# Two transformer layers on one Trainium2 chip: 16 of 74 down projections in three passes over split operands

## The chip, the cores and the metric

The kernel runs on all 8 cores of one Trainium2 chip. Each core does the whole of two layers for its own 1024 tokens (four sequences of 256); no data passes between cores. The metric is the device time in microseconds of the slowest core. Each core has TensorE (matrix products, called PE in the profile, its weight loads PEld), VectorE (DVE), ScalarE (ACT), GpSimd (POOL) and SyncE (SP), which here only issues DMAs. Each engine works through its own queue in order.

## The reference, cut to what matters

All is float32, and the outputs have to agree with a float32 reference:

```
x = layernorm(x + L0_attention(x))       # linear attention with memories, 16 heads
x = layernorm(x + L0_ffn(x))             # 2 shared experts of 256, 8 routed of 256, top 2
x = layernorm(x + L1_attention(x))       # causal softmax attention, 8 heads of 128
x = layernorm(x + L1_ffn(x))             # 1 shared expert of 64, 32 routed of 64, top 8
# one expert: combine[:, e] * ((silu(x @ w1.T) * (x @ w3.T)) @ w2.T), and all are added up
```

All experts are computed for all tokens, and a weight, zero for most, scales each expert's hidden values before the down projection.

## The kernel before, in words

A core's tokens lie as columns (128 features on the partitions), in two groups of 512. The two expert layers over two groups give four expert stretches, in code `PHASES`: (layer 0, group 0), (0, 1), (1, 0), (1, 1). A stretch is cut into tiles of 128 hidden rows: 20 tiles in layer 0 (4 shared, 16 routed), 17 in layer 1 (1 shared, 16 routed with two experts each), so 74 in all.

A tile of an expert stretch goes through these steps, by generator:
- `up` on TensorE: gate projection and up projection, each by `three_pass` (lines 302 to 304): weight and x are both split into a high and a low half of type float32r, and high x high, high x low and low x high are added in PSUM. Each pass moves 512 columns. They go to a ring of 3 PSUM banks (6 in the last stretch), so a later tile's pass waits until VectorE has read the bank.
- `gates` on ScalarE (line 926): tanh of the gate into the hidden tile `hid`. There are 8 slots (`HELD`), and tile n waits until the down projection of tile n - 8 is done.
- `hidden` on VectorE (lines 1285 and 1291, or 1293 in shared experts): (tanh + 1) x gate, then x up.
- `weighting` on GpSimd (line 1384): times the expert's row of weights, which SP broadcasts from DRAM (`row_w`).
- `down` on TensorE (line 714): native float32 product of the down weights and the hidden tile, added in one PSUM bank, `F_ACC`, over all tiles of the stretch. In the trace one such product is two matmul records with two weight loads. The last tile of all is done in two halves of 256 columns (line 703), with its weighting on VectorE (line 1300).

The high half of a split is a ScalarE copy with output type float32r, the low half a subtraction: x on VectorE (`split_lo`, line 990), weight chunks on GpSimd (line 1391) after the ScalarE copy of line 935. The weights come in 22 chunks through two buffers, `raw`. The weight matrices of the second layer's attention are chunks 10 to 12.

Which generator advances next on an engine is written out by hand in a string for each engine (`PE_ORDER`, `ACT_ORDER`, ...): each letter advances one generator by one step. F is the up, tanh, hidden or weighting work of the next tile, E the down projection, W the weight chunks, R the row broadcasts, S the stores of the combine weights, x and y the heads of the first attention for group 0 and 1, b its factors for group 1, C and D the second attention's scores and projections, N the last norms. As each engine is in order, a step that waits holds back all behind it. The strings let the attention of one group run between the experts of the other. Where group 1's first attention runs between tiles of the first stretch, its factors are scaled on ScalarE (line 841), split (847 on ScalarE, 1193 on VectorE) and spread on TensorE (lines 541 and 542); line 855 copies the local part to `y_sb`.

Twenty small products on zeros start TensorE (`WARM`). Then the first attention of both groups fills the time to about 52 us, in which the chain changes between TensorE and VectorE.

Of the kernel before, what the change touches and what calls it, by code (L numbers as in the profile page):

```python
# [67 lines left out]
HELD = 8  # L68
# [28 lines left out]

def phase_of(n):

    i = max(k for k in range(len(PHASES)) if FIRST_TILE[k] <= n)  # L100
    return i, n - FIRST_TILE[i]
# [7 lines left out]
    "WWWWWWWWWWSWRRWRRRRRRWWWSRRRRRRRRWWWWWWWSRRRRRRRRRRRRRRRRSRRRRRRRRRRRRRRRRNN"  # L109
)  # L110
PE_ORDER = (
    "AAAAABaAAMAAaaAAxAABBBxBxxxxxxxxxxBxBbBBBBbxbyxFFFBFBxFFEFEFyFFFEEFFFEFyyFyyyyyyyyFyFFFEEEFFFEyEFFFE"
    "FFFyFFFEFFEEyFFFEFFFEEEFFFEFFFFEFFFCFFEEFFFEFCFFFECCCFFCCCCFFCCFFCCFCCcCFCCcuCCuCCcECCcuCCcuCCcuFCuc"
    "CCFcCCcCuuCcuEcCucuFcuFcuEucEcuFuFFFuEEEFEFFFuEFuEEFFFEEEEEuFFDFFEFFFFDEFEFFDDDFFDDDDFFDDFDDFDDdFDDd"
    "DDdDvDDdvDDvdDvDdvDdvDdvDdvDvdDFdvDDvDdFDdvDvdFFdvEvdEvFFvFFEEEFEFvFFFvEEEEFFFFFFvFFFFFFFFEEEFEFFFFF"
    "FFNEEEEEFFFFFFFFFFEEEFEFEEEEEEEEENN"
)
ACT_ORDER = (
    "AAAAABgaaMmmCmBaBaBWxWWWWnWbnxWnxWFxFnWWxnFFWbFyFbWFFFWFyFFyFFFFyFyFFFFFWFFWFFWFCFWCFFCWFCCCCFcWCccu"
    "cCuccCucFucCucucWcucucucucFuucuuFuFuWFFWuFFuuFFuFFDFFDFDFDDDDFdFDddvFDvddvdDdvdvDvdvvdvdvdvdvdvddvvF"  # L120
    "vFFFvFvFvFFFvFFFFFFFFFNFFFFFNN"
)
DVE_ORDER = (
    "AAAAAAAqAmagmmaAAaAAmBamaaamaBBBarBxxnBxBxBBxBBnxbnbnbxbxFxFFbFbFbFFbFFFFbFFFyFyFyyyFyFFFFFFyFFFFFFy"
    "FFyFFFFFFFFFFFFFFFFCFFCFFFFFFFCFFFCCFCFFFCCFuCCuCCuuCCCuuCuCFCFCuCuCuCCCuCuCCuuCuFCFuFFFFuuFFFFFFFuF"
    "uuFFDFFDFFFFFFFDFFDFDDFFFDDFvDFFDDvvDFDDvDvDvDvDvDDvDDvDvDFvDDvDDvDvvFFvFFvFFFFFFvFFvvFFFFFFFFFFFFFN"
    "FFFNFFFFFFFFFFFFFFFFFFFFNNNNNN"
)
POOL_ORDER = (
    "mmmWWWWWAWnnnWWnWWnWFWFFFWBFFFFFFFFFFFFWWCFFFWFWFWFFFCWCCCCCCFCCCWCCCCCFCFWFCFFWFFDFFFFFFFFDFDDDDDDD"  # L130
    "DDDFDDDDDFFDFFFFFFFFFFFNFFFFFFFFN"
# [9 lines left out]
def build(nc, xT, w_l0, early, late, second, gate, bias0, w_ffn0, w_ffn1, w_dn0, w_dn1, w_l1, out):  # L141
    ctx = ExitStack()
    with ctx:
# [36 lines left out]
        spread_raw, spread = part(late_sb, LATE, "spread")[0:DEN, :], sb("spread", [DEN, (MEMS + 1) * P], F32R)  # L180
        wo0, iota8, router0_sb, router1_sb = (part(late_sb, LATE, n) for n in ("wo", "iota8", "router0", "router1"))
        b_sb, bv_sb, pe_sb = (part(l1_sb, SECOND, n) for n in ("b", "bv", "pe"))
        tri = part(l1_sb, SECOND, "tri").rearrange("p (a b) -> p a b", a=2)
        pe_k, b_k = sb("pe_k", [P, GT]), sb("b_k", [P, 1])
# [4 lines left out]
        mw_sb = sb("mw_sb", [P, MEMS, P])  # L189


        hid = sb("hid", [P, HELD, GT])
        row_w = sb("row_w", [P, ROW_RING, GT])
# [83 lines left out]
        gate_ready, up_ready, th_ready, s_ready = (sem(f"f_{n}") for n in ("gate", "up", "tanh", "silu"))  # L277
        h_ready, w_ready, last_weighted = sem("f_h"), sem("f_weighted"), sem("f_last_weighted")
# [21 lines left out]
        def three_pass(out_, w_hi, w_lo, m_hi, m_lo, start=True, stop=True):  # L300

            nc.tensor.matmul(out_, w_hi, m_hi, start=start, stop=False)  # L302
            nc.tensor.matmul(out_, w_hi, m_lo, start=False, stop=False)  # L303
            return nc.tensor.matmul(out_, w_lo, m_hi, start=False, stop=stop)  # L304
# [32 lines left out]
        def f_bank(n, part):  # L337

            i, t = phase_of(n)
            return F_RINGS[i][(2 * t + part) % len(F_RINGS[i])]  # L340

# [71 lines left out]
        def _(pe):  # L413
# [276 lines left out]
            def down():  # L690
                for n in range(ALL_TILES):
# [7 lines left out]
                    if n == ALL_TILES - 1:  # L699
                        for k in range(2):  # L700
                            c = slice(k * SEQ, (k + 1) * SEQ)
                            pe.wait_ge(last_weighted, k + 1)
                            last = nc.tensor.matmul(F_ACC[:, c], ffn_dn[1][:, t * P:(t + 1) * P], hid[:, n % HELD, c],
# [5 lines left out]
                        continue  # L709
                    if weighted(n):  # L710
# [769 lines left out]
```

## Time and profile before

| | us |
|---|---|
| median of 3 runs | 327.95 (327.37 to 328.25) |
| profiled execution | 327.65 |
| its span, slowest core (core 2) | 325.9 |
| spans of all cores | 323.6 to 325.9 |
| first expert stretch, TensorE | about 53 to 131 |
| last expert stretch, TensorE | about 275 to 318 |

The span is the time from the first to the last instruction of the slowest core. The profile has one row for each instruction of each engine; the views used are the page (busy time by engine and by line), the busy time in stretches, the list of waits, the instructions in order of time, and the chain of work that ended last, which is followed back from the last instruction. The granted TensorE clock was 1.00 of full speed in all stretches until 300 us.

### The profile page before, as it was taken

How to read it: one execution, taken by the hardware profiler on the slowest of the kernel's cores; microseconds unless marked ns; L12 is line 12 of the kernel's file. 1: busy time of each engine (PE TensorE's matmuls, PEld its weight loads, DVE VectorE, ACT ScalarE, POOL GpSimd, SP SyncE). 2: the span in 40 equal slices, each digit the busy share in tenths (PEclk: the TensorE clock that was granted, in tenths of full speed). 3: DMA queues.
4: the chain of work that ended last, by engine and by line, in shares of the span. 5: the costliest groups of instructions: out<-in, count | busy, mean ns of one | idle time of the engine just before them, and what ended most of it. 6: DMA issues, size and time to landing. Idle time of an engine off the chain costs nothing.

```text
span 325.9 us, 5091 instructions; the slowest of 8 cores (323.6 to 325.9 us)
## 1 busy us (share of the span) xinstructions
PE 314.7 (97%) x1540; PEld 234.6 (72%) x1540; DVE 218.7 (67%) x656; ACT 150.8 (46%) x375; POOL 161.6 (50%) x177
## 2 busy tenths in 40 slices
PE   8989989999999999999999999999999999999991
PEld 8766986659676677888887676688888766766650
DVE  1698996875778587565543679868536378867453
ACT  3327275561433246676675342556765533223310
POOL 0013485663755449673653650756435364087441
PEclk9999999999999999999999999999999999999997
DMA  2780332593100931210000000566000000166401
GB/s 65 218 326 3 92 97 74 67 279 93 32 1 4 219 103 33 64 35 0 5 13 1 2 0 9 179 190 151 2 0 0 4 0 2 38 195 212 112 2 32
DMA packets 13151, 24.07 MB, mean 74 GB/s; under 512 B 2036, under 2 KB 3444, under 8 KB 12868
## 3 DMA queue, kind: packets, MB, share of 16 engines
q1 hardware_dynamic: 12708, 23.41, 26.0%
q10 hardware_dynamic: 416, 0.33, 0.3%
q8 instruction: 13, 0.21, 0.3%
q14 instruction: 14, 0.11, 0.1%
HBM read 23.05 MB, written 0.69 MB: 73 GB/s over the span
## 4 chain that ended last, share of the span: by engine, by line
PE 83%; DVE 9%; issue 2%; ACT 2%; DMA 2%; POOL 1%; DVEq 1%; POOLq 0%; ACTq 0%
PE bank L714 16%; PE bank L302 13%; PE bank L304 12%; PE bank L303 12%; PE bank L658 4%; PE bank L622 4%; PE bank L646 3%; PE bank L548 2%; PE bank L738 2%; PE bank L621 2%; PE bank L660 2%; PE bank L486 2%; DMA raw<-in_w_l 2%; DVE hid L1106 1%; PE bank L529 1%
## 5 line engine op out<-in xcount | busy, mean ns | idle before, releaser
L1384 POOL TENSOR_TENSOR hid<-hid,row_w 128x512 f32<-128x512 f32 x63 | 81.8, 1304 | 58.0 <-DVE hid L1291 43.8
L926 ACT ACTIVATE hid<-bank 128x512 f32<-128x512 f32 x74 | 44.2, 597 | 80.9 <-PE bank L304 50.3
L1285 DVE SCALAR_TENSOR_TENSOR hid<-hid,bank 128x512 f32<-128x512 f32 x74 | 50.5, 682 | 36.5 <-ACT hid L926 36.4
L302 PE MATMUL bank<-x_hi,ffn_hi 128*128 128x512 f32 x148 | 70.2, 474 | 0.4 <-DVE hid L1285 0.2
L714 PE MATMUL bank<-hid,ffn_dn 128*128 128x512 f32 x146 | 69.3, 593 | 0.0
L304 PE MATMUL bank<-x_hi,ffn_lo 128*128 128x512 f32 x148 | 58.2, 394 | 0.0
L303 PE MATMUL bank<-x_lo,ffn_hi 128*128 128x512 f32 x148 | 58.0, 392 | 0.0
L1291 DVE TENSOR_TENSOR hid<-bank,hid 128x512 f32<-128x512 f32 x64 | 44.1, 689 | 4.7 <-PE bank L304 3.1
L1372 POOL TENSOR_TENSOR scratch<-scratch 128x128 f32<-128x128 f32 x64 | 31.1, 508 | 23.3 <-DVE scratch L1267 23.3
L302 PEld LDWEIGHTS bank<-x_hi,ffn_hi 128*128 128x128 f32 x148 | 27.9, 188 | 16.6 <-issue 7.8
L714 PEld LDWEIGHTS bank<-hid,ffn_dn 128*128 128x128 f32 x146 | 26.5, 189 | 18.3 <-issue 14.6
L303 PEld LDWEIGHTS bank<-x_lo,ffn_hi 128*128 128x128 f32 x148 | 27.9, 189 | 9.0 <-issue 5.0
L902 ACT ACTIVATE scratch<-scratch 128x128 f32<-128x128 f32 x64 | 28.4, 447 | 12.0 <-DVE scratch L1255 11.9
L304 PEld LDWEIGHTS bank<-x_hi,ffn_lo 128*128 128x128 f32 x148 | 27.8, 188 | 6.4
L1391 POOL TENSOR_TENSOR ffn_lo<-raw,ffn_hi 128x512 fp32r<-128x512 f32 (+1 forms) x19 | 24.2, 1282 | 14.2 <-ACT ffn_hi L935 14.2
L1361 POOL TENSOR_TENSOR scratch<-scratch 128x512 f32<-128x512 f32 x8 | 10.2, 1280 | 30.3 <-ACT scratch L819 30.3
L913 ACT ACTIVATE scratch<-bank 128x384 f32<-128x384 f32 x32 | 15.5, 484 | 11.8 <-PE bank L646 10.2
L1349 POOL TENSOR_TENSOR rstd<-var_eps,half 128x4 f32<-128x4 f32 x8 | 8.1, 1009 | 25.1 <-DVE var_eps L984 25.1
L658 PE MATMUL bank<-scratch 128*128 128x256 f32 x64 | 19.1, 380 | 0.0
L622 PE MATMUL bank<-scratch 128*128 128x256 f32 x64 | 19.1, 380 | 0.0
L1253 DVE CUSTOM_DVE_ANT_0 scratch<-bank,l_sb 128x128 f32<-128x128 f32 x32 | 9.2, 288 | 13.4 <-PE bank L622 13.0
L935 ACT ACTIVATE ffn_hi<-raw 128x512 fp32r<-128x512 f32 (+1 forms) x19 | 11.7, 620 | 11.7 <-DMA raw<-in_w_ffn 6.9
(192 smaller groups left out, 525.6 us busy)
## 6 DMA issues: line engine op xcount, KB each, us to landing
row_w<-cw_dram SPq DMA_DIRECT2D x64, 128.0 KB, 3.2
raw<-in_w_ffn SPq DMA_DIRECT2D x18, 256.0 KB, 2.9
row_w<-cw_dram SPq DMA_DIRECT2D x16, 256.0 KB, 7.7
ffn_dn<-in_w_dn SPq DMA_DIRECT2D x1, 1280.0 KB, 10.7
raw<-in_w_l SPq DMA_DIRECT2D x3, 384.0 KB, 7.9
ffn_dn<-in_w_dn SPq DMA_DIRECT2D x1, 1088.0 KB, 14.9
late_sb<-in_late SPq DMA_DIRECT2D x1, 696.0 KB, 6.6
resid<-in_xT SPq DMA_DIRECT2D x2, 256.0 KB, 4.9
```

Of the source, the lines that this page charges most:

```text
L302: nc.tensor.matmul(out_, w_hi, m_hi, start=start, stop=False)
L303: nc.tensor.matmul(out_, w_hi, m_lo, start=False, stop=False)
L304: return nc.tensor.matmul(out_, w_lo, m_hi, start=False, stop=stop)
L622: nc.tensor.matmul(SCORE[:, P:SC], qT[:, h % 2, o + P:o + SEQ], kT[:, o:o + SEQ], start=True, stop=True)\
L658: nc.tensor.matmul(ATTN[:, o:o + SEQ], vw[:, 2 * qv, c], pT[:, v % 2, 0:SEQ], start=(v == 0), stop=False, skip_group_check=True)
L714: nc.tensor.matmul(F_ACC[:], ffn_dn[PHASES[i][0]][:, t * P:(t + 1) * P], hid[:, n % HELD, :], start=(t == 0), stop=(n == FIRST_TILE[i + 1] ...
L902: last = nc.scalar.activation(prob[:, r, c], prob[:, r, c], ACT.Exp, scale=-1.0, bias=nm[:, r, b:b + 1], accum_out=rs[:, r, b:b + 1])
L926: nc.scalar.activation(hid[:, n % HELD, :], f_bank(n, 0)[:], ACT.Tanh, scale=0.5).then_inc(th_ready, 1)
L1285: nc.vector.scalar_tensor_tensor(out=h, in0=h, scalar=1.0, in1=f_bank(n, 0)[:], op0=ALU.add, op1=ALU.mult).then_inc(s_ready, 1)
L1291: nc.vector.tensor_tensor(h, f_bank(n, 1)[:], h, ALU.mult).then_inc(h_ready, 1)
L1372: last = nc.gpsimd.tensor_tensor(v, v, rr[:, p % HELD_P, b:b + 1].broadcast_to(v.shape), ALU.mult)
L1384: nc.gpsimd.tensor_tensor(h, h, row_w[:, row, :], ALU.mult).then_inc(w_ready, 1)
```

## The change

Down projections of 16 tiles are done in three passes over split operands: in the first stretch tiles 5, 7, ..., 19, in the last tiles 1, 3, ..., 15. The other 58 stay as they were. For this
- the hidden tile, after its weighting, is copied by ScalarE to a high half (new generator `high_halves`, letter H) and VectorE subtracts to get the low half (`low_halves`, letter L). There are two slots for these halves (`HELD_HI`), so the third waits for the down projection of the first;
- the down weights of these tiles are split once in chunks of 512 columns, two for each layer (`down_weights`, letter X, on ScalarE and GpSimd). So that the tiles of a chunk lie together the host permutes the columns of the down weights. The second layer's two chunks go where the first layer's were;
- to make room, `mw_sb` shares the memory of `mem_sb`, `pe_k` that of the raw `spread`, and the DMA scratch is set to 8192;
- the order strings of all five engines are new. On SP row broadcasts 2 to 7 now stand ahead of weight chunk 11. On TensorE down projections and heads of the attention stand at other places between the up passes.

```diff
+HELD, HELD_HI = 8, 2
+THREE_PASS = ((5, 7, 9, 11, 13, 15, 17, 19), (), (), (1, 3, 5, 7, 9, 11, 13, 15))
+DIVIDED = [tuple(sorted({t for i in (2 * l, 2 * l + 1) for t in THREE_PASS[i]})) for l in range(2)]
...
-    "WWWWWWWWWWSWRRWRRRRRRWWWSRRRRRRRRWWWWWWWSRRRRRRRRRRRRRRRRSRRRRRRRRRRRRRRRRNN"
+    "WWWWWWWWWWSWRRRRRRRRWWWWSRRRRRRRRWWWWWWWSRRRRRRRRRRRRRRRRSRRRRRRRRRRRRRRRRNN"
...
+                    if divided(n):
+                        k, m = sum(divided(j) for j in range(n)), down_cols(layer, t)
+                        pe.wait_ge(dn_split, len(DIVIDED[0]) // TILES * layer + m.start // GT + 1)
+                        pe.wait_ge(hid_lo_ready, k + 1)
+                        three_pass(F_ACC[:], dn_hi[:, m], dn_lo[:, m], hid_hi[:, k % HELD_HI, :], hid_lo[:, k % HELD_HI, :],
+                                   start=False, stop=False, skip_group_check=True).then_inc(down_done, 1)
+                        yield
+                        continue
...
+            def high_halves():
+                made = [n for n in range(ALL_TILES) if divided(n)]
+                for k, n in enumerate(made):
+                    if k >= HELD_HI:
+                        act.wait_ge(down_done, made[k - HELD_HI] + 1)
+                    if weighted(n):
+                        act.wait_ge(w_ready, weighted(n))
+                    else:
+                        act.wait_ge(h_ready, n + 1)
+                    nc.scalar.activation(hid_hi[:, k % HELD_HI, :], hid[:, n % HELD, :], ACT.Copy).then_inc(hid_hi_ready, 1)
+                    yield
+
+            def down_weights():
+                for c in range(2 * len(DIVIDED[0]) // TILES):
+                    layer, part_, _ = down_part(c)
+                    if layer:
+                        act.wait_ge(down_done, last_use(c - len(DIVIDED[0]) // TILES) + 1)
+                    act.wait_ge(dn_loaded[layer], 16)
+                    nc.scalar.activation(dn_hi[:, part_], ffn_dn[layer][:, part_], ACT.Copy)\
+                        .then_inc(dn_hi_done, 1)
+                    yield
...
+            def low_halves():
+                made = [n for n in range(ALL_TILES) if divided(n)]
+                for k, n in enumerate(made):
+                    dve.wait_ge(hid_hi_ready, k + 1)
+                    nc.vector.tensor_tensor(hid_lo[:, k % HELD_HI, :], hid[:, n % HELD, :],
+                                            hid_hi[:, k % HELD_HI, :].bitcast(F32), ALU.subtract).then_inc(hid_lo_ready, 1)
+                    yield
...
+            def down_weights():
+                for c in range(2 * len(DIVIDED[0]) // TILES):
+                    layer, part_, _ = down_part(c)
+                    pool.wait_ge(dn_hi_done, c + 1)
+                    nc.gpsimd.tensor_tensor(dn_lo[:, part_], ffn_dn[layer][:, part_],
+                                            dn_hi[:, part_].bitcast(F32), ALU.subtract).then_inc(dn_split, 1)
+                    yield
```

ScalarE's order in the first stretch shows what moved there. Before it ran `W10 b1 F4 y0 F5 b2`; now it runs `W10 b1 y0 b2 F4 F5` (a letter with the number of its step or tile). TensorE's ran `E2 E3 F5b F6a F6b E4 F7a y2 y3 F7b`; now `E2 E3 y2 F5b F6a F6b y3 F7a F7b y4` (a for the gate, b for the up projection). TensorE's last letters were `E5 E6 E7 F16a E8 F16b E9 ... E15 E16 E16`; now they are `E7 E8 F15a F15b F16a F16b E9 ... E15 E16 E16`.

## Rows read from the trace of the kernel before

**Rows 1.** The page, first part: busy time of each engine, share of the span, instructions.
```profile
PE 314.7 (97%) x1540; PEld 234.6 (72%) x1540; DVE 218.7 (67%) x656; ACT 150.8 (46%) x375; POOL 161.6 (50%) x177
```

**Rows 2.** Busy us of each engine in stretches of time, granted clock, DMA share, GB/s.
```profile
53.00:92.00 39.00, 38.84 (x190) 28.03 (x190) 28.27 (x68) 17.70 (x36) 21.29 (x18) 1.00 0.45 112
...
282.00:311.00 29.00, 29.00 (x107) 19.29 (x106) 19.25 (x39) 8.60 (x17) 17.84 (x15) 1.00 0.52 155
```

**Rows 3.** Groups by line: count, busy us, mean ns, idle before.
```profile
L302 PE MATMUL bank<-x_hi,ffn_hi 128*128 128x512 f32 x148 | 70.2, 474 | 0.4 <-DVE hid L1285 0.2
L714 PE MATMUL bank<-hid,ffn_dn 128*128 128x512 f32 x146 | 69.3, 593 | 0.0
L1285 DVE SCALAR_TENSOR_TENSOR hid<-hid,bank 128x512 f32<-128x512 f32 x74 | 50.5, 682 | 36.5 <-ACT hid L926 36.4
L1291 DVE TENSOR_TENSOR hid<-bank,hid 128x512 f32<-128x512 f32 x64 | 44.1, 689 | 4.7 <-PE bank L304 3.1
```

**Rows 4.** TensorE in order of time: start us, busy us; two runs of passes.
```profile
65.74 1.88 PE L714 MATMUL bank<-hid,ffn_dn 128*128 128x512 f32 x4
...
93.00 0.40 PE L303 MATMUL bank<-x_lo,ffn_hi 128*128 128x512 f32 x1
...
94.62 0.39 PE L304 MATMUL bank<-x_hi,ffn_lo 128*128 128x512 f32 x1
...
301.17 0.39 PE L303 MATMUL bank<-x_lo,ffn_hi 128*128 128x512 f32 x1
...
305.94 0.39 PE L303 MATMUL bank<-x_lo,ffn_hi 128*128 128x512 f32 x1
```

**Rows 5.** The chain that ended last, in order of time: start us, us, what.
```profile
83.17 2.58 PE bank L714 x6
...
309.13 0.31 PE bank L302
...
311.47 6.01 PE bank L714 x14
```

**Rows 6.** ScalarE's weight copies by line; the split of x, ns min/median/max.
```profile
L935 ACT ACTIVATE ffn_hi<-raw 128x512 fp32r<-128x512 f32 x18 | 11.3, 631 | 10.7 <-DMA raw<-in_w_ffn 6.9 <-PE bank L304 3.7
L990 DVE TENSOR_TENSOR x_lo<-resid,x_hi x8: 671/694/1729, 6.7 to 270.7; 128x512 fp32r<-128x512 f32 x8
```

**Rows 7.** Before 30 us in order of time; DMA issues: count, KB each, us to landing.
```profile
8.76 0.43 SPq L405 DMA_DIRECT2D ffn_dn<-in_w_dn x1
26.54 1.27 POOL L1361 TENSOR_TENSOR scratch<-scratch 128x512 f32<-128x512 f32 x1 [4.64 <-ACT scratch L819]
...
ffn_dn<-in_w_dn SPq DMA_DIRECT2D x1, 1280.0 KB, 10.7
raw<-in_w_l SPq DMA_DIRECT2D x3, 384.0 KB, 7.9
```

**Rows 8.** VectorE in the last 20 us, idle time before in brackets.
```profile
308.14 0.69 DVE L1285 SCALAR_TENSOR_TENSOR hid<-hid,bank 128x512 f32<-128x512 f32 x1 [3.77 <-ACT hid L926]
...
313.62 0.76 DVE L1300 TENSOR_TENSOR hid<-hid,row_w 128x256 f32<-128x256 f32 x2
318.38 0.76 DVE L1314 TENSOR_TENSOR y_sb<-bank,resid 128x256 f32<-128x256 f32 x2 [4.01 <-PE bank L703]
```

**Rows 9.** The chain from 59 to 68 us.
```profile
59.84 4.92 DMA raw<-in_w_l
...
65.53 0.89 ACT scratch L841 x2
...
67.68 0.50 PE bank L302
```

**Rows 10.** VectorE and GpSimd side by side, near 127 and 190 us.
```profile
127.62 1.79 POOL L1384 TENSOR_TENSOR hid<-hid,row_w 128x512 f32<-128x512 f32 x1
...
190.27 1.28 POOL L1384 TENSOR_TENSOR hid<-hid,row_w 128x512 f32<-128x512 f32 x1 [0.76 <-DVE hid L1291]
...
191.00 1.10 DVE L990 TENSOR_TENSOR x_lo<-resid,x_hi 128x512 fp32r<-128x512 f32 x1 [0.28 <-ACT resid L759]
```

More of the change, by code:

```diff
@@ L95, with divided, order_of_down @@
 SECOND = (("b", L1_HEADS + 1), ("bv", 1), ("pe", GT), ("tri", 2 * P))
+def divided(n):
+    i, t = phase_of(n)
+    return t in THREE_PASS[i]
+def order_of_down(layer):
+    first = DIVIDED[layer]
+    return first + tuple(t for t in range(NT[layer]) if t not in first)
 def phase_of(n):
@@ L132 @@
+    "DDDDDDDDDDDDDFFDFFFFFNFFFFFFFFFFFFFFN"
 )
@@ L298, in cols, with three_pass @@
             return slice(g * GT, (g + 1) * GT)
[L300 to L304, printed above, removed]
+        def three_pass(out_, w_hi, w_lo, m_hi, m_lo, start=True, stop=True, **more):
+            nc.tensor.matmul(out_, w_hi, m_hi, start=start, stop=False, **more)
+            nc.tensor.matmul(out_, w_hi, m_lo, start=False, stop=False, **more)
+            return nc.tensor.matmul(out_, w_lo, m_hi, start=False, stop=stop, **more)
         def chunk(j):
@@ L340, in f_bank, with down_cols, down_part, last_use @@
             return F_RINGS[i][(2 * t + part) % len(F_RINGS[i])]
+        def down_cols(layer, t):
+            k = order_of_down(layer).index(t)
+            return slice(k * P, (k + 1) * P)
+        def down_part(c):
+            layer, k = divmod(c, len(DIVIDED[0]) // TILES)
+            return layer, slice(k * GT, (k + 1) * GT), DIVIDED[layer][TILES * k:TILES * (k + 1)]
+        def last_use(c):
+            layer, _, mine = down_part(c)
+            return max(FIRST_TILE[i] + t for i in (2 * layer, 2 * layer + 1) for t in THREE_PASS[i] if t in mine)
         def weighted(n):
@@ L702, in down @@
                             pe.wait_ge(last_weighted, k + 1)
-                            last = nc.tensor.matmul(F_ACC[:, c], ffn_dn[1][:, t * P:(t + 1) * P], hid[:, n % HELD, c],
+                            last = nc.tensor.matmul(F_ACC[:, c], ffn_dn[1][:, down_cols(1, t)], hid[:, n % HELD, c],
                                                     start=False, stop=k == 1, skip_group_check=True)
@@ L1400, in _ @@
             in_order(POOL_ORDER, dict(
-                A=attention0(0), m=a0_sums(0), n=a0_sums(1), B=attention0(1), C=attention1(0), D=attention1(1), F=weighting(), W=weights(),
+                A=attention0(0), m=a0_sums(0), n=a0_sums(1), B=attention0(1), C=attention1(0), D=attention1(1), F=weighting(), X=down_weights(), W=weights(),
                 N=last_norms()))
@@ L1444, with tiles @@
     a["gate"], a["bias0"] = g["L0_attn_gate"], g["L0_ffn_expert_bias"]
-    def tiles(gates, ups, downs):
+    def tiles(layer, gates, ups, downs):
         up = [np.concatenate([w.reshape(-1, DM) for w in ws]).reshape(-1, P, DM).transpose(2, 0, 1) for ws in (gates, ups)]
-        down = np.concatenate([w.swapaxes(1, 2).reshape(-1, DM) for w in downs]).reshape(-1, P, DM).swapaxes(0, 1)
+        down = np.concatenate([w.swapaxes(1, 2).reshape(-1, DM) for w in downs]).reshape(-1, P, DM)[list(order_of_down(layer))].swapaxes(0, 1)
         return np.stack(up, axis=2).reshape(P, -1), down.reshape(P, -1)
```

56 lines of the change are left out of this document (30 added, 26 removed).

## The prediction

> **What bounds the kernel now.** Read the busy shares first: TensorE works in 97% of the span, the next engine (VectorE) in 67% [rows 1]. Then the stretches in time: in the first half of the first expert stretch (53 to 92 us) TensorE is busy for 38.84 of 39 us, in the last stretch (282 to 311 us) for 29.00 of 29, while VectorE has about a third of the time free, ScalarE more than half, GpSimd some 40% [rows 2]. The groups by line show almost no idle time ahead of TensorE's: 0.0 before the down projections, 0.4 us in all before 148 first passes [rows 3]. So in both stretches the time is the sum of TensorE's instructions, and what shortens them moves all that follows. The reader must not price a matmul by the mean durations (474 and 593 ns [rows 3]): these overlap, since one starts before the last has drained. The price is the step from start to start.
>
> **The passes on TensorE.** First stretch: a pass of a three-pass projection starts at 93.00 us and the seventh after it at 94.62, 1.62/7 = 0.231 us a step [rows 4]. In the last stretch 21 steps take 305.94 - 301.17 = 4.77, 0.227 us each [rows 4]. A native fp32 down projection is two matmul records; six take 2.58 us and fourteen 6.01 in the chain [rows 5], 0.429 to 0.430 each, 0.859 us per tile. The change replaces two records by three passes:
> - 8 tiles in the first stretch: 0.859 - 3 x 0.231 = 0.166 us each, 1.33 us;
> - 8 tiles in the last: 0.859 - 3 x 0.227 = 0.178 us each, 1.42 us.
>
> Together 2.75 us off TensorE. This assumes that the fp32r step of the projections holds for a down projection too, whose operands lie elsewhere. The nearest rows bound it: with 0.227 everywhere the gain is 2.85 us, and with a weight load exposed ahead of each tile (a first pass took 0.31 instead of 0.23 in the chain [rows 5]) 0.08 x 16 = 1.3 us of it go. I take 2.75, since in the steady rows all three loads are hidden.
> The Trainium skill ("FP8 and Floating Point Precision", section TensorE Precision Notes) says that true fp32 is four passes through the array. By a fourth of the native tile's 0.859 us the gain would be 0.215 x 16 = 3.4 us; the rows say less, as the fp32r step is longer than a fourth of the native tile.
>
> **What is added beside it.** Each of the 16 tiles gets a ScalarE copy to its high half (nearest: the weight chunks' copies, 631 ns [rows 6]) and a VectorE subtraction (nearest: the split of x, median 694, 671 to 1729 ns [rows 6]). That is 10.1 us of ScalarE and 11.1 us of VectorE. Four chunks of down weights are split once each: 4 x 0.63 on ScalarE and, by a product of the same size, 4 x 1.27 on GpSimd [rows 7]. In the last stretch two tiles, one split, need of VectorE 2 x (0.682 + 0.689) [rows 3] + 0.69 = 3.43 us, of TensorE 4 x 0.681 + 0.859 + 0.681 = 4.26 us. So TensorE still sets the pace, and I cost this work at nothing; if its cover went, each subtraction would be 0.69 us or more. The path of a split tile from weighting to down projection grows by 0.63 + 0.69 = 1.3 us; the down projections stand several instructions behind, so that hides too, as long as the engines' written orders keep up. ScalarE's wait for the weighting (in its in-order queue) holds back the next tanh; the two slots of halves add a wait for the down projection two split tiles back.
> The first two weight chunks come before 30 us: GpSimd is idle 4.64 us before its product at 26.54, waiting for ScalarE, which waits for TensorE [rows 7], and 1.27 and 0.63 fit in. The down weights were issued at 8.76 us and landed 10.7 us later [rows 7], at 19.5, when ScalarE has just done its first copy of that stage: no cost (late by 1 us it would cost up to 1 us, as this stage is a chain). The third and fourth chunk stand at the end of the first stretch; GpSimd's 1.27 us delay two weightings with TensorE five or more instructions behind. The two tiles that now share memory with others are written by ScalarE after work that ended some us earlier: nothing. The smaller DMA scratch and the permuted columns change no transfer: nothing.
> **The end.** Before, VectorE was idle 3.77 us at 308.14, and the last halves were weighted at 313.62 + 0.76 = 314.38, 4.0 us before TensorE had finished at 318.38 [rows 8]. After the last gate and up passes seven down projections and the last tile follow. Four of the seven become split: 7 x 0.859 = 6.0 us shrinks to 3 x 0.859 + 4 x 0.681 = 5.3. The last split tile needs its weighting, a copy and a subtraction queued behind the weighted halves: 314.4 + 0.7 = 315.1, TensorE comes to it at 311.3 + 3 x 0.859 + 3 x 0.681 = 315.9. Hidden, with 0.8 us to spare. The norm after it is unchanged.
>
> **What the new orders move.** One place of before is a real stall. Chunk 10 of the weights is issued at 59.84, lands 4.92 us later, and ScalarE stands in front of it. Then it scales factors (65.53 + 0.89 = 66.42) and does a tanh, VectorE follows, and TensorE starts at 67.68 [rows 9], where it had done its four down records at 65.74 + 4 x 0.43 = 67.46 [rows 4]. That is 0.22, the first pass behind the wait runs 0.50 instead of 0.23 [rows 9], and two more such waits follow before 72 us: some 0.9 us lost. In the new order ScalarE does, after the same chunk and the same factors, first the y copy and the high half of the factors (at most 0.63 each [rows 6], I take 0.55), and only then the tanh of tile 4; TensorE has the spreading of the factors ahead of the next up pass. So the chain reads 66.42 + 2 x 0.55 + VectorE's low half 0.69 = 68.2: TensorE waits 68.2 - 67.46 = 0.75 us at the spreading, and then as VectorE is late by as much for tiles 4, 5 and 6, two waits of some 0.2 us with 0.27 for the pass behind each: 1.7 us instead of 0.9, **0.8 us given back**. Its ends are rivals 1 and 3. Row loads 2 to 7 now pass weight chunk 11 in SP's queue: the rows come earlier, and chunk 11 is needed only after tile 9, more than 10 us later. SP's other orders stay.
>
> **The sum.** The profiled execution took 327.65 us (span 325.9 and 1.75 around it). 327.65 - 2.75 + 0.8 = 325.7. It lay 0.3 under the median of 327.95; on the median's footing the forecast is **326.0 us**, 0.6% faster.
>
> **Rivals.**
> 1. The stall goes altogether. Before, the next chunk of 384 KB was issued 1.3 us behind chunk 10 and shared the transfer time with it; now it comes after the rows. If chunk 10 lands 1.7 us sooner for that, neither the 0.8 nor the old 0.9 us is lost: 326.0 - 1.7 = 324.3. Against: eight row broadcasts follow in its place.
> 2. GpSimd and VectorE block each other. Where a subtraction of VectorE with both inputs in SBUF met a weighting of GpSimd, one waited: x split at 191.00 took 1.10 us, ending 0.55 after GpSimd's product (190.27 + 1.28); near 127.6 VectorE was first and GpSimd's product took 1.79 [rows 10]. The 16 new subtractions are of this kind, and each comes just after a weighting, when the next is running. Free they cost 0.69, blocked up to 0.69 + 0.8. From tile 5 of the last stretch on VectorE then needs 12 x 1.37 + 7 x 1.1 = 24.1 us, with 7 x 0.69 it is 21.3, and TensorE needs 23 x 0.681 + 4 x 0.681 + 5 x 0.859 = 22.7 until the last up pass. 1.4 us over gives 326.0 + 1.4 = 327.4. Against it: 3.77 us of VectorE's slack stand there [rows 8].
> The Trainium skill ("SBUF — State Buffer", section Who interferes with whom) states it as a rule: a VectorE instruction with two SBUF inputs contends with a GpSimd instruction that reads SBUF, and whoever issues first blocks the other. The trace agrees [rows 10].
> 3. Slower: the stall at 65 us grows. The chunk of 384 KB landed in 4.92 us, but the median of the three such is 7.9 [rows 7, 9]. With eight row broadcasts issued right behind it, not two, it may land as late as that; the factors, tanh and TensorE all come 3.0 us later, as nothing else is ready for TensorE. 326.0 + 3.0 = 329.0. It decides from 2.0 us later on, a landing 6.9 us after the issue. Against: the row transfers had crowded it before as well.
>
> **How the numbers follow.** The forecast 0.48, rival 1 0.16, rival 2 0.24, rival 3 0.12. A difference under 0.3% (1.0 us) can't be told from none. Faster by more: 0.46 of the forecast's, all of rival 1, a third of rival 2: 0.70. Within: 0.20. Slower by more: 0.10, nearly all rival 3. The range from rival 1 to somewhat over rival 2: 324.2 to 328.2; the exposed loads (1.3 us) lie inside.
>
> **What would show it.** Right: three passes in 0.68 to 0.70 us from start to start against 0.86; TensorE still full in both stretches; the subtractions near 0.7 in the median with some of 1.1 to 1.5; a wait of some 0.75 us ahead of the factor spreading near 68 us; last halves weighted before TensorE needs them. Wrong: gaps on TensorE behind the low halves in the last 30 us (rival 2), a landing of chunk 10 beyond 67 us (rival 3), or passes of the down projection at another step than those of the projections.

## The result: 0.3% faster, half of what was forecast

The changed kernel took 327.07 us in the median (326.34 to 327.84, 21 runs), the kernel before 328.05 (21 runs): ratio 0.9971, 95% interval 0.9962 to 0.9980, 0.98 us less. The forecast was 2.0 us less. Two more comparisons on other chips gave 0.9995 (0.9982 to 1.0007) and 0.9989 (0.9973 to 1.0004). The intervals of these two reach 1, so the time of the slowest core alone doesn't show the gain there. The direction was right, the size was not.

The time of a run is that of its slowest core, and one core of eight is often late. Where few tenths matter I use a second measure, the *mean span*: the spans of all eight cores, averaged over the compared runs of a kernel (standard error 0.04 to 0.10 us). In four comparisons the kernel before has 324.72, 324.84, 324.83 and 324.89 us. The changed one lies 0.51 and 0.70 us under it on the same chip. So the direction holds in all three comparisons, and in this measure the gain is a quarter to a third of the 2.0 us that were forecast.

The profile after, core 3. First the page (busy time, then groups by line):

```profile
PE 312.5 (96%) x1556; PEld 236.3 (73%) x1556; DVE 235.1 (72%) x672; ACT 163.5 (50%) x395; POOL 168.0 (52%) x181
...
L1349 DVE SCALAR_TENSOR_TENSOR hid<-hid,bank 128x512 f32<-128x512 f32 x74 | 50.4, 682 | 22.0 <-ACT hid L968 21.7
...
L755 PE MATMUL bank<-hid,ffn_dn 128*128 128x512 f32 x114 | 56.4, 594 | 0.0
...
L1371 DVE TENSOR_TENSOR hid_lo<-hid,hid_hi 128x512 fp32r<-128x512 f32 x16 | 17.4, 1088 | 1.2 <-ACT hid_hi L980 1.1
```

Against [rows 1] TensorE lost 2.2 us of busy time and VectorE gained 16.4. The 16 low halves (L1371) took 1.09 us each, where the prediction counted 0.69. VectorE's idle time ahead of L1349 fell from 36.5 us [rows 3] to 22.0: its slack is a good deal smaller.

The same two stretches as in [rows 2]:

```profile
53.00:92.00 39.00, 38.34 (x194) 29.05 (x194) 31.76 (x74) 19.39 (x39) 23.84 (x19) 1.00 0.45 113
...
282.00:311.00 29.00, 28.63 (x114) 20.29 (x112) 26.41 (x45) 12.74 (x23) 19.47 (x15) 1.00 0.55 157
```

TensorE was idle 0.16 and 0.00 us there before; now 0.66 and 0.37. In the last stretch VectorE went from 19.25 of 29 us to 26.41. TensorE in order of time, a three-pass tile and a native one (start, us):

```profile
300.85 0.39 PE L320 MATMUL bank<-hid_hi,dn_hi 128*128 128x512 f32 x1
...
301.53 0.40 PE L320 MATMUL bank<-x_hi,ffn_hi 128*128 128x512 f32 x1
...
302.24 1.02 PE L755 MATMUL bank<-hid,ffn_dn 128*128 128x512 f32 x2
...
303.33 0.39 PE L321 MATMUL bank<-x_lo,ffn_hi 128*128 128x512 f32 x1
```

Three passes take 301.53 - 300.85 = 0.68 us. From the native tile's start to the second pass behind it are 1.09 us, less one pass of 0.23: 0.86. The step that the prediction took from the projections holds for the down projection. Now what TensorE waited for (us in total, times, longest), after and then before:

```profile
PE bank L518 <- DVE scratch L1198: 1.7, 3, 0.7
...
PE bank L539 <- DVE scratch L1184: 0.8, 1, 0.8
PE bank L543 <- DVE scratch L1238: 0.7, 1, 0.7
PE bank L573 <- DVE v_lo L1257: 0.7, 1, 0.7
...
PE bank L320 <- DVE hid_lo L1371: 0.4, 1, 0.4
```

```profile
PE bank L514 <- DVE wcol L1180: 0.9, 1, 0.9
...
PE bank L511 <- DVE scratch L1174: 0.6, 1, 0.6
PE bank L486 <- DVE scratch L1134: 0.6, 2, 0.3
PE bank L507 <- DVE scratch L1120: 0.2, 1, 0.2
PE bank L486 <- DVE hid L1106: 0.2, 1, 0.2
```

L518, L539 and L543 (L486, L507 and L511 before) belong to the first attention, ahead of all expert work, and all of these waits but that of L573 and of hid_lo lie before 50 us. In that stage TensorE waits 1.7 + 0.8 + 0.7 = 3.2 us after and 0.9 + 0.6 + 0.6 + 0.2 + 0.2 = 2.5 before. Besides the written order, the change adds there only the two early chunks of down weights on ScalarE and GpSimd; e2 and e4 below tell the two apart.

**A ledger.** I took the starts of TensorE's records on all eight cores, and from each step the ordinary step of its kind (0.23 for a pass, 0.43 for a native record, and so on). The sum of the ordinary steps from the first gate pass to the end fell from 263.62 to 260.91, 2.71 us; the prediction had 2.75. What the steps take over that, by stretch (time from the first gate pass, which begins near 52 us; mean of eight cores; one profile of the kernel before, three of the changed one). On the profiled cores the last down projection of the first stretch ends at 116.5 us in the kernel before, not near 131, and at 112.7 in the changed one, that is 64 and 60 us after the first gate pass. So the third row of the table takes in the start of the second stretch too.

| stretch, us from the first gate pass | before | changed, three profiles |
|---|---|---|
| first gate pass begins | 52.25 | 52.73, 52.97, 52.63 |
| 14 to 20 (the stall at 67 us) | 0.26 | 0.39, 0.39, 0.18 |
| 39 to 78 (end of the first stretch, start of the second) | 0.28 | 0.55, 0.55, 0.55 |
| 78 to 137 | 0.63 | 0.85, 0.86, 0.85 |
| 137 to 157 (end of the second stretch, first tiles of the third, 190 to 209 us) | 0.66 | 1.16, 1.05, 1.25 |
| 210 to 229 | 0.43 | 0.17, 0.18, 0.18 |
| 229 to 243 (first three-pass tile of the last stretch) | 0.08 | 0.81, 0.37, 0.56 |
| 260 to 280 (end) | 0.86 | 0.97, 0.91, 0.88 |

From the first gate pass to TensorE's last record the three profiles are 0.86, 1.54 and 1.40 us shorter than before, so their steps take 1.2 to 1.9 us more over the ordinary ones; the rows above hold 1.1 to 1.7 of that.

So the passes took as much work off TensorE as was worked out, and part of it was lost again in small pieces, most of them where the prediction had put nothing. The experiments ask which edit each piece belongs to.

### The profile page after: what moved, and what is told of

It is laid out like the page before. It is cut to its first block, busy times and chain, and to the rows that moved or that the text cites. A ratio compares the mean times of both kernels' runs of the same rounds, so it can differ in the third digit from the quotient of the medians.

```text
span 325.6 us, 5196 instructions; the slowest of 8 cores (322.9 to 325.6 us)
## 1 busy us (share of the span) xinstructions
PE 312.5 (96%) x1556; PEld 236.3 (73%) x1556; DVE 235.1 (72%) x672; ACT 163.5 (50%) x395; POOL 168.0 (52%) x181
## 4 chain that ended last, share of the span: by engine, by line
PE 76%; DVE 11%; issue 4%; DMA 3%; ACT 2%; POOL 1%; DVEq 1%; POOLq 0%; ACTq 0%
PE bank L320 13%; PE bank L322 12%; PE bank L321 12%; PE bank L755 11%; PE bank L690 4%; PE bank L654 4%; PE bank L678 3%; PE bank L653 2%; PE bank L692 2%; PE bank L518 2%; DMA resid<-in_xT 2%; PE bank L580 2%; DMA raw<-in_w_l 2%; DVE scratch L1198 1%; DVE hid L1170 1%
## 5 line engine op out<-in xcount | busy, mean ns | idle before, releaser
L1456 POOL TENSOR_TENSOR hid<-hid,row_w 128x512 f32<-128x512 f32 x63 | 83.1, 1329 | 52.1 <-DVE hid L1355 34.2
L1349 DVE SCALAR_TENSOR_TENSOR hid<-hid,bank 128x512 f32<-128x512 f32 x74 | 50.4, 682 | 22.0 <-ACT hid L968 21.7
L755 PE MATMUL bank<-hid,ffn_dn 128*128 128x512 f32 x114 | 56.4, 594 | 0.0
L755 PEld LDWEIGHTS bank<-hid,ffn_dn 128*128 128x128 f32 x114 | 20.5, 189 | 9.2 <-issue 6.0
L1371 DVE TENSOR_TENSOR hid_lo<-hid,hid_hi 128x512 fp32r<-128x512 f32 x16 | 17.4, 1088 | 1.2 <-ACT hid_hi L980 1.1
```

Source lines behind the costliest of these rows:

```text
L755: nc.tensor.matmul(F_ACC[:], ffn_dn[layer][:, down_cols(layer, t)], hid[:, n % HELD, :], start=(t == 0), stop=(n == FIRST_TILE[i + 1] - 1) ...
L1349: nc.vector.scalar_tensor_tensor(out=h, in0=h, scalar=1.0, in1=f_bank(n, 0)[:], op0=ALU.add, op1=ALU.mult).then_inc(s_ready, 1)
L1456: nc.gpsimd.tensor_tensor(h, h, row_w[:, row, :], ALU.mult).then_inc(w_ready, 1)
```

## The experiments

Theory A: the new written orders (the strings that set each engine's sequence) cost time by themselves, ahead of the first gate pass and in the middle. Theory B: the side work (halves on VectorE and ScalarE) costs it, as it makes TensorE wait. Rival: the passes give less than their steps say.

**First group: the change taken apart.** The changed kernel once more, beside three variants.

e1: halves made and waited for, the product native.

```diff
-  three_pass(F_ACC[:], dn_hi[:, m], dn_lo[:, m], hid_hi[...], hid_lo[...], ...)
+  nc.tensor.matmul(F_ACC[:], ffn_dn[layer][:, m], hid[:, n % HELD, :], ...)
```

e2: `divided(n)` returns False, and the letters H, L and X are out of the orders. e3: the low half by an instruction with one input in SBUF; the subtraction is left out.

```diff
-  nc.vector.tensor_tensor(hid_lo[...], hid[...], hid_hi[...].bitcast(F32), ALU.subtract)
+  nc.vector.tensor_scalar(hid_lo[...], hid[...], 2.0 ** -13, None, ALU.mult, ALU.add, accum_out=lo_sum[:, k:k + 1])
```

a0_after: 

> The changed kernel again, on the chip on which the next three run, as their base. Every theory: 0.3% under the kernel before, some 327.1 us. Its profile gives the time of the first up pass and TensorE's waits once more: if the first stretch begins late again by 0.5 us on the mean of the cores (52.7 against 52.25 us), that belongs to the change (the two early chunks); if it begins at 52.3, it was the noise of the first transfers.

e1: 

> The new orders, the high and low halves and the split down weights are all made and waited for, but the 16 tiles go through the native product, so only the passes are undone. Theory A (TensorE gains the full 2.7 us, and 1.8 us of it go elsewhere, into waits of the orders and the side work): 2.7 us over the changed kernel, 329.8 us. Theory B (the gain itself is smaller, since TensorE waits in these stretches anyway): under 2 us over it, 328 to 329.

e2: 

> The new orders of all engines alone: no halves, no split down weights, all 74 down projections native. Theory A1 (the waits come from the copies and subtractions, above all VectorE's subtractions that block and are blocked by GpSimd): within 0.4 us of the kernel before. Theory A2 (they come from where the steps now stand in the orders): 1 to 1.8 us slower than before, 329 to 329.8.

e3: 

> As the changed kernel, but the low half is made from one SBUF input (the hidden tile times a constant, with a running sum written out) in place of the subtraction with two, so that it should not block with GpSimd; the low half then holds something else. Theory A1: the low halves take 0.6 to 0.8 us each without exception and the time falls by 0.7 to 1.3 us, to about 326. Theory A2: the low halves get shorter, the time falls by less than 0.4 us.

| kernel | ratio to before (95%) | mean span | against before |
|---|---|---|---|
| a0, changed | 0.9995 (0.9982 to 1.0007) | 324.21 | -0.51 |
| e1, side work, native product | 1.0059 (1.0045 to 1.0074) | 326.32 | +1.60 |
| e2, orders only | 1.0039 (1.0026 to 1.0052) | 325.88 | +1.16 |
| e3, one input | 0.9990 (0.9974 to 1.0007) | 323.92 | -0.80 |

The orders alone cost 1.16 us, the side work on top of them 1.60 - 1.16 = 0.44, and the passes on top of both give 1.60 + 0.51 = 2.11. That lies between what e1's two theories expected (2.7, under 2). The steps of the passes sum to 2.71 and the time shows 2.11; that the rest goes into waits that only appear when TensorE comes sooner is argued here, and the last group bears on it. Of these two the orders cost more. But the forecast had 0.8 us for them already, and nothing for the side work. a0 itself missed: 0.3% under the kernel before was expected, and it is 0.05% under it.

e3 tells how VectorE and GpSimd get in each other's way. One tile's view (ns min/median/max) of the changed kernel and of e3:

```profile
L1371 DVE TENSOR_TENSOR hid_lo<-hid,hid_hi x16: 677/1012/1771, 74.3 to 315.2; 128x512 fp32r<-128x512 f32 x16
```

```profile
L1372 DVE TENSOR_SCALAR_CACHE_REDUCE hid_lo<-hid x16: 674/679/686, 73.3 to 313.9; 128x512 fp32r<-128x512 f32 x16
```

With two inputs in SBUF 677 to 1771 ns, with one never over 686. The Trainium skill ("SBUF — State Buffer", section Who interferes with whom) states that a VectorE instruction with two SBUF inputs contends with a GpSimd instruction that reads SBUF, and that one with at most one such input does not, outside the two-port modes. The trace agrees: up to 1.1 us is added with two, nothing with one. But taking all of it away (16 x 0.4 = 6.5 us of VectorE, less 16 x 0.08 for the read of the sum that e3 adds) moved the mean span by 0.29 us only (some 0.13 of error), and the ratio not measurably.

**Second group: three places.** e4: the old order of TensorE, ScalarE and VectorE ahead of the first gate pass; the early weight chunks X stay.

```diff
-  PE  "AAAAABaAAMAaAaAAxAABBBxxxxxxxxBxxxBxBb..."   DVE "AAAAAAAAqgmmaAamaAAAmBamaaamaBaBBxxrBBxBxBnxBBnB..."
+  PE  "AAAAABaAAMAAaaAAxAABBBxBxxxxxxxxxxBxBb..."   DVE "AAAAAAAqAmagmmaAAaAAmBamaaamaBBBarBxxnBxBxBBxBBn..."
-  ACT "AAAAABgaaMmXmXCmaBaBBW..."
+  ACT "AAAAABgaaMmXmXCmBaBaBW..."
```

e5: the old orders between the first stretch's end and the second attention's projections. e6: in PE_ORDER the last stretch's E3.1 and E3.2 one gate pair later (`...FFNFFFFEFFE FEFFFEEFF...` becomes `...FFNFFFFEFFF FEEFFEEFF...`). e7: all three.

e4: 

> The changed kernel, with the order of TensorE, ScalarE and VectorE ahead of the first gate pass put back as it was before the change; only the two early weight chunks of the halves keep their new places on ScalarE. Theory (the new order ahead of the first gate pass costs 0.5 to 0.65 us, because the cumulative matmuls of the first attention reach VectorE's sums too early, shown by one wait of 0.65 us in the changed kernel and in the one with the new orders alone): the first gate pass begins 0.5 to 0.65 us earlier, that wait is gone and the time is 0.5 to 0.7 us below the changed kernel, about 327.0 where that one takes 327.7. Rival (the early weight chunks or the later landing of the weights delay the start, not the order): the wait stays or the gate passes start as late as in the changed kernel, and the time is within 0.2 us of it.

e5: 

> The changed kernel, with the old orders of all four engines between the end of the first expert stretch and the projections of the second attention, where the change itself has no work. Theory (the new interleaving of that stretch, which the prediction took at nothing, costs 0.5 to 0.7 us in small waits of TensorE, most of it between 190 and 210 us of the span): the time is 0.5 to 0.7 us below the changed kernel, about 327.1 where that one takes 327.7, and those waits are back at what they were before the change. Rival (those waits come from where the first stretch leaves the engines, whatever order follows): the time is within 0.2 us of the changed kernel and the waits stay.

e6: 

> The changed kernel, with the first down projection in three passes of the last stretch (tile 1) and the one behind it issued one gate pair later, so that TensorE has two more passes before it needs the low half of tile 1. Theory (TensorE waits 0.3 to 0.7 us for that half, as VectorE makes it late between the last sums of the second attention): that wait is gone, and the time is 0.3 to 0.6 us below the changed kernel, about 327.3 where that one takes 327.7. Rival (the wait only moves to the next half or to the gate pair behind): the time is within 0.2 us of the changed kernel.

e7: 

> The changed kernel with the three edits together: the old order ahead of the first gate pass, the old orders between the end of the first stretch and the second attention's projections, and tile 1 of the last stretch one gate pair later. Theory (three separate costs that add up, 0.6 + 0.6 + 0.4): 1.3 to 1.8 us below the changed kernel, about 326.1 where that one takes 327.7 and the kernel before 327.6, so that it is the fastest of the three. Rival (they share one cause, the place of the last transfer or of an engine behind them, and only the largest counts): 0.3 to 0.8 us below the changed kernel.

| kernel | ratio to before (95%) | mean span | against before |
|---|---|---|---|
| e4, old start | 0.9954 (0.9940 to 0.9969) | 323.41 | -1.43 |
| e5, old middle | 0.9989 (0.9975 to 1.0002) | 324.40 | -0.44 |
| e6, tile 1 later | 0.9979 (0.9970 to 0.9988) | 324.14 | -0.70 |
| e7, all three | 0.9957 (0.9943 to 0.9971) | 323.50 | -1.34 |

e4 is the find: 0.73 to 0.92 us better than the changed kernel (-0.70 and -0.51), somewhat more than expected, and its interval lies wholly under the changed kernel's in two of the three comparisons. Its waits of TensorE, on core 2:

```profile
PE bank L320 <- DVE hid_lo L1371: 1.1, 1, 1.1
...
PE bank L546 <- DVE wcol L1244: 0.9, 1, 0.9
...
PE bank L543 <- DVE scratch L1238: 0.6, 1, 0.6
PE bank L518 <- DVE scratch L1198: 0.6, 2, 0.3
...
PE bank L539 <- DVE scratch L1184: 0.2, 1, 0.2
```

The first attention's waits are back to those of the kernel before, the 1.7 is 0.6, and the first gate pass starts at 52.09 instead of 52.6 to 53.0. The early weight chunks are not the cause: e4 has them, and e2, which has none, starts its first gate pass at 52.96. The starts of TensorE's records show where the new order lost it: between 13 and 21 us its cumulative matmuls and their neighbours wait 1.00, 0.73 and 0.77 us over the ordinary step, on every core, for VectorE's products; before and in e4 they wait 0.40, 0.40, 0.47 and 0.98, 0.25 us less in all. Near 45 us it is 0.65 instead of 0.43, near 48 us 0.84 instead of 0.77. That is 0.54 us of the 0.7 to 0.9; where the rest lies stays open.

e5 and e6 miss: the theory's 0.5 to 0.7 and 0.3 to 0.6 did not come. In e5 the ledger's 137 to 157 is 0.99 with the old orders too (0.66 before), and 39 to 78 rose from 0.55 to 1.40: small waits stand between 60 and 65 us after the first gate pass, where the two orders meet. So it is no clean undo. In e6 the waits moved: 0.36 us between 229 and 243 and 0.44 between 243 and 257, where the changed kernel has 0.37 to 0.81 and 0.09. e7 is e4 with those two, and no better: it is 0.64 to 0.83 us under the changed kernel, not the 1.3 to 1.8 of its theory, so the three costs don't add up.

**Third group: what holds tile 1.** Its row of routing weights comes back from DRAM. After, core 0, in order of time:

```profile
281.50 0.33 SPq L389 DMA_DIRECT2D cw_dram<-cwT  x1
284.73 7.57 SPq L408 DMA_DIRECT2D row_w<-cw_dram  x12
...
289.28 1.28 POOL L1456 TENSOR_TENSOR hid<-hid,row_w 128x512 f32<-128x512 f32 x1 [15.34 <-DMA row_w<-cw_dram]
...
290.65 0.63 ACT L980 ACTIVATE hid_hi<-hid 128x512 fp32r<-128x512 f32 x1 [2.03 <-POOL hid L1456]
...
291.31 0.69 DVE L1371 TENSOR_TENSOR hid_lo<-hid,hid_hi 128x512 fp32r<-128x512 f32 x1 [1.05 <-ACT hid_hi L980]
...
292.15 0.48 PE L320 MATMUL bank<-hid_hi,dn_hi 128*128 128x512 f32 x1 [0.53 <-DVE hid_lo L1371]
```

The kernel before, core 2:

```profile
280.83 0.33 SPq L357 DMA_DIRECT2D cw_dram<-cwT  x1
282.54 10.04 SPq L376 DMA_DIRECT2D row_w<-cw_dram  x16
...
285.99 1.27 POOL L1384 TENSOR_TENSOR hid<-hid,row_w 128x512 f32<-128x512 f32 x1 [11.87 <-DMA row_w<-cw_dram]
```

This chain (row, 1.28 us of GpSimd, 0.63 of ScalarE, 0.69 of VectorE) ends in TensorE's wait. Before, GpSimd begins with the first row at 284.2 to 286.0 on the eight cores; on the seven changed ones where it waited for the row, at 286.2 to 290.6.

e8 is e4 with rows that are there early: the second layer's weighting reads what the first layer stored, so the tiles are weighted by the wrong rows and the outputs are wrong, but the work is the same. e9 is the same edit in the kernel before. e10 is e4 with tile 1 native again.

```diff
e8, e9:
-  sp.wait_ge(cw_stored, 16 * (i + 1))
+  sp.wait_ge(cw_stored, 16 * (min(i, 1) + 1))
-  src = cw_dram[i][e, :].partition_broadcast(P // per)
+  e = slice((per * r + k) % L0_E, (per * r + k) % L0_E + 1)
+  src = cw_dram[min(i, 1)][e, :].partition_broadcast(P // per)
   and in SP_ORDER the store S eight rows later, twice
e10:
-  THREE_PASS = (..., (1, 3, 5, 7, 9, 11, 13, 15))
+  THREE_PASS = (..., (3, 5, 7, 9, 11, 13, 15))
```

e8: 

> The kernel with the old order ahead of the first gate pass (e4), in which the rows of routing weights of the second layer's two stretches are read from what the first layer stored, so that they are on the chip long before their tiles: the second layer's weighting is then by the wrong rows, and everything else is done as before. Theory (with the change, TensorE's waits around 205 to 212 us and around 289 us are waits for rows that come back from DRAM 3 to 5 us after they are asked for: GpSimd weights a tile 1.3 us, and a tile in three passes then needs 0.6 us of ScalarE and 0.7 us of VectorE more before TensorE can have it): the wait of 0.65 us before the first three-pass tile of the last stretch goes, and about 0.5 us of those around 207 us; the time is 0.6 to 1.1 us below e4. Rival (the halves themselves are late, or VectorE is full there): within 0.3 us of e4.

e9: 

> The kernel before the change with the same edit of the rows as e8 (the second layer's weighting by the first layer's rows, which are there early). Theory (the rows cost the changed kernel more than the one before, as its tiles need them earlier and have 1.3 us more of work behind them): here only 0 to 0.3 us is to be had, since TensorE's waits in those two places come to about 0.3 us. Rival (the rows' way through DRAM costs both kernels the same, and the change has nothing to do with it): it gains as much as e8 gains over e4, 0.6 us or more.

e10: 

> e4 with the first of the eight three-pass tiles of the last stretch (tile 1) native again, so that 15 tiles are in three passes. Theory (the first weighted tile of that stretch waits for its row, and its two halves put 1.3 us behind that): the pass saving falls by 0.17 us, the wait of 0.4 to 0.7 us before it goes but may move in part to the next three-pass tile (tile 3), so the time is 0.2 to 0.5 us below e4. Rival (the wait only moves on): 0.1 to 0.2 us above e4.

a1: 

> The changed kernel once more, beside the variants on the same chip. If the order ahead of the first gate pass is worth what the trace says (0.65 us), it is 0.5 to 0.8 us above what e4 would have on this chip, and its ratio to the kernel before lies between 0.997 and 0.9995, as in the two comparisons so far.

| kernel | ratio to before (95%) | mean span | against before |
|---|---|---|---|
| e8, e4 with early rows | 0.9952 (0.9939 to 0.9964) | 323.23 | -1.60 |
| e9, before with early rows | 0.9989 (0.9979 to 0.9999) | 324.61 | -0.22 |
| e10, e4 with tile 1 native | 0.9951 (0.9939 to 0.9963) | 323.25 | -1.58 |
| a1, changed | 0.9989 (0.9973 to 1.0004) | 324.13 | -0.70 |

My theory falls (it expected 0.6 to 1.1 us from e8, and less in e9): early rows give 1.60 - 1.43 = 0.17 us in the changed kernel and 0.22 in the one before, so the two can't be told apart (each has some 0.1 of error), and the rows' way through DRAM shows as no special cost of the change. e8's trace (core 0; its lines lie one lower) says why the wait before tile 1 shrinks to 0.29 us on every core and does not go:

```profile
288.32 5.49 POOL L1457 TENSOR_TENSOR hid<-hid,row_w 128x512 f32<-128x512 f32 x4
...
288.76 1.41 DVE L1372 TENSOR_TENSOR hid_lo<-hid,hid_hi 128x512 fp32r<-128x512 f32 x1
...
290.31 0.47 PE L320 MATMUL bank<-hid_hi,dn_hi 128*128 128x512 f32 x1
```

With the row early, GpSimd is weighting other tiles while VectorE subtracts, the subtraction takes 1.41 instead of 0.69 us, and TensorE waits for it until 290.31. So the late row and the blocked half stand in for each other. That would also explain why e3 alone and e8 alone bring so little; the two together were not tried.

e10 gives up 0.17 us of pass saving and is 0.15 us better than e4 in the mean, less than two standard errors. The expected 0.2 to 0.5 was too much. Among the versions that compute everything its ratio is the lowest (326.13 us against 327.77), but it can't be told from e4 (0.9954) or e7 (0.9957). Its slowest core is on average 1.05 us over the mean of the cores, against 1.1 to 1.5 in the changed kernel and 0.9 to 1.05 in the one before.

**Fourth group: which stretch gives back.** e11: e2 with the old start. e12: e4 with three passes in the last stretch alone. e13: e4 with three passes in the first alone. e10b: e10 again.

```diff
e12:
-  THREE_PASS = ((5, 7, 9, 11, 13, 15, 17, 19), (), (), (1, 3, 5, 7, 9, 11, 13, 15))
+  THREE_PASS = ((), (), (), (1, 3, 5, 7, 9, 11, 13, 15))
e13:
+  THREE_PASS = ((5, 7, 9, 11, 13, 15, 17, 19), (), (), ())
```

e11: 

> The new orders alone (all down projections native, no halves made), but with the old order ahead of the first gate pass. By the differences so far (the new orders cost 1.16 us in the mean span of the cores, the start of them 0.72), the theory that the rest of the new orders costs 0.3 to 0.5 us expects a mean span 0.3 to 0.5 us above the kernel before. Rival (with a good start the rest of the orders costs nothing, since the waits further on only took up what the late start had left): within 0.15 us of it.

e12: 

> e4 (changed kernel, old start) with three passes in the last stretch alone; the eight tiles of the first stretch native, without their halves, though the halves of their weights are still made. The passes of the first stretch save 1.36 us of TensorE's work. Theory (the saving of the first stretch is given back in part before the second layer's routing, which begins no earlier after the first gate pass than in the kernel before: 146.6 us after it in both): the mean span is only 0.6 to 1.0 us above e4. Rival (the first stretch keeps its saving and the last one loses): 1.3 to 1.5 us above e4.

e13: 

> e4 with three passes in the first stretch alone; the eight tiles of the last stretch native, without their halves, though the halves of their weights are still made. The passes of the last stretch save 1.36 us of work, and the waits for the row and the halves of tile 1 and of the last tiles take some 0.3 to 0.7 us. Theory: the mean span is 0.7 to 1.1 us above e4. Rival (the last stretch keeps its whole saving): 1.3 to 1.5 us above e4. If e12 and e13 together lose clearly less than 2.7 us against e4, the passes' saving is given back in both.

e10b: 

> The version with the old start and tile 1 of the last stretch native, once more: 0.9951 of the kernel before in its first comparison. It holds if the interval again lies below 0.998, that is below that of the changed kernel; the time is then about 1.5 us below the kernel before.

| kernel | ratio to before (95%) | mean span | against before |
|---|---|---|---|
| e11, orders only, old start | 1.0014 (1.0002 to 1.0027) | 325.29 | +0.40 |
| e12, last stretch only | 0.9992 (0.9980 to 1.0005) | 324.43 | -0.46 |
| e13, first stretch only | 0.9980 (0.9969 to 0.9992) | 324.21 | -0.68 |
| e10b, e4 with tile 1 native | 0.9958 (0.9944 to 0.9973) | 323.37 | -1.52 |

All three fell in the range that the theory gave. The rest of the new orders costs 0.40 us even with a good start. The first stretch's passes are worth 1.43 - 0.46 = 0.97 us of their 1.36, the last stretch's 1.43 - 0.68 = 0.75 (each with some 0.1 of error). The pieces add up: 0.97 + 0.75 = 1.72, where e11 and e4 lie 1.83 apart. Against the native stretch of e12 the ledger has 0.55 instead of 0.25 us between 39 and 78, and against e13 0.4 to 0.8 instead of 0.09 between 229 and 243. In e4 0.20 us of the first stand right in front of the first stretch's last three-pass tile, on every core, and nearly all of the second in front of tile 1 of the last stretch. So 0.5 to 0.9 of the 1.0 us given back stands where TensorE needs the new halves. No run makes the passes without the side work, so that all of it is the side work's is not shown. e10b repeats e10.

## Why the prediction was half right

In mean spans the changed kernel reads: passes -1.36 and -1.36; given back around them in the first stretch 0.39, in the last 0.61; orders ahead of the first gate pass +0.73 to +0.92; other orders +0.40. The sum is -0.4 to -0.6, measured -0.51 and -0.70. Most of these terms are differences from the changed kernel or e4, so the sum had to come near; the one independent value is e2 less e11, 0.76 us for the start, which agrees with 0.73 to 0.92.

The forecast was -2.75 + 0.8 = -1.95. The 1.25 to 1.45 us that are missing are, to within 0.1, two of its terms: about 1.0 beside the passes, where it had nothing, and 1.13 to 1.32 for the orders, where it had 0.8. The first is the larger miss in size, the second the larger miss in mechanism.

- **What bounds it:** right. TensorE is busy in 96% of the span, and every gain and loss came as its steps and gaps.
- **The passes, 2.75 us:** right in the work, 2.71 by the steps. The step of 0.227 to 0.231 us and the native 0.859 carried over to a new place and new operands. By the Trainium skill's rule of four passes for true fp32 ("FP8 and Floating Point Precision", section TensorE Precision Notes) it would have been 3.4; the runs bear out the rows.
- **Side work at nothing:** the step that failed by size. It costs 0.44 us in e1 against e2, and around the faster passes about 1.0 us is given back in the two stretches (0.39 and 0.61). The balance "VectorE 3.43 us, TensorE 4.26 us for two tiles" was an average; the cost is the latency of one tile's chain. In front of tile 1 of the last stretch this chain starts with a row that lands late, and ends in a subtraction that is blocked when the row is early.
- **The early weight chunks at nothing:** right. e4 keeps them, and its first attention waits as the kernel before.
- **The orders, 0.8 us in one place and nothing elsewhere:** the step that failed by its mechanism. The named stall came as described on the profiled core. TensorE waits there until 68.47 us (forecast 68.2), 0.66 us (forecast 0.75). But on core 1 the profile shows no idle time before the same instruction:

```profile
68.47 0.51 PE L573 MATMUL bank<-v_hi,spread 80*128 80x512 f32 x1 [0.66 <-DVE v_lo L1257]
```

```profile
67.14 0.57 PE L573 MATMUL bank<-v_hi,spread 80*128 80x512 f32 x1
```

  It hangs on when chunk 10 lands on each core, and the prediction had read one core, the slowest. On core 0 of the kernel before ScalarE begins to copy the chunk 3.1 us after its issue:

```profile
58.50 0.33 SPq L385 DMA_DIRECT2D raw<-in_w_l  x1
...
61.59 0.84 ACT L935 ACTIVATE wa_hi<-raw 128x768 fp32r<-128x768 f32 x1 [1.20 <-DMA raw<-in_w_l]
```

  Over the eight cores that is 3.1 to 4.9 us before and 3.1 to 5.0 after, and core 2, from which the 0.9 us of stall were read, has the 4.9. Counted from the first gate pass, TensorE reaches a pass behind this place at the same time within 0.02 us on five cores before, and 0.2, 0.6 and 0.7 us later on the three others; after, within 0.03 us on four cores, and 0.2 (core 1), 0.4, 0.8 and 1.2 us later on four. In the ledger's mean over eight cores the stall is 0.26 us before and 0.18 to 0.39 after: nearly nothing of the 0.8. The real cost of the orders, 1.16 us (e2), lay where the prediction had not looked: 0.7 to 0.9 in the reordered letters before the first gate pass, 0.4 behind it. That the size of this term came near is chance.
- **The end, hidden with 0.8 us to spare:** nearly. 0.86 us over the ordinary steps before, 0.88 to 0.97 after; TensorE loses up to a tenth of a us more there.
- **Rival 1 (stall gone, 324.3)** and **rival 3 (chunk 10 late, 329.0):** neither came. For most cores there was no stall that could go.
- **Rival 2 (GpSimd blocks VectorE, 327.4):** its time is nearest the measured one, and its durations came (median 1.01, up to 1.77 us). But e3 shows that they explain 0.29 us, not 1.4: VectorE's slack took them.

Open: which letters of the middle orders cost the 0.40 us. The ledger puts most of it at 190 to 209 us (1.0 to 1.3 against 0.66), and neither the old middle orders (0.99) nor early rows (1.00) took it away alone. Open too is how much of the 1.0 us given back is the side work's. Old middle orders and early rows together were not tried.

## What to carry to other kernels

Price a change of instruction on a full engine by start-to-start steps; that held to 0.04 us of TensorE's work, though not all of the work became time. Then go through every place where the written order of any engine differs, also far from the work, and follow who releases whom there. A few letters moved in the first attention, where TensorE and VectorE wait for each other in turn, cost 0.7 to 0.9 us, up to a third of the 2.71 that 16 tiles earned. Read a stall on all cores before pricing it: the one at 67 us was that of the slowest core. For a new chain ahead of the full engine, compare its latency in the worst tile (the first after a transfer), not its busy time per tile. And put one part back at a time: the old start, one edit, made the gain 1.4 to 1.6 us from 0.5 to 0.7.

## What the runs showed of the hardware

A VectorE instruction of 128x512 with two SBUF inputs took 677 to 1771 ns beside GpSimd's products; with one input 674 to 686, all 16. Before, the first row read is issued 1.70 to 1.73 us after the store of the routing weights in the last stretch on all eight cores; after, 1.7 on three cores and 2.9 to 3.2 on the other five. No run here says what lengthens it. The first gate pass begins up to 1.5 us apart on the cores of one run (51.35 to 52.87 before), so a stall read on the slowest core alone may be that core's only.
